# The first attention of an eight-core layer as one instruction stream: softmax on the diagonal blocks, head pairs in transposed form, and the neighbouring chunks' projections between them

**Profiler page.** One profiled execution on the slowest core, in us unless ns is written; L12 is line 12 of the kernel. 1 busy time (PEld: TensorE's weight loads), 2 busy tenths in 40 slices (PEclk: granted clock), 3 DMA queues, 4 the chain that ended last, 5 costly groups with the idle time before them and its releaser, 6 DMA issues.

```text
span 5995.8 us, 84184 instructions; the slowest of 8 cores (5853.0 to 5995.8 us)
## 1 busy us (share of the span) xinstructions
PE 4370.3 (73%) x27960; PEld 2356.2 (39%) x27960; DVE 2156.0 (36%) x5418; ACT 1627.8 (27%) x2821; POOL 772.8 (13%) x767
## 2 busy tenths in 40 slices
PE   0049888888952599898366778777787713999899
PEld 0024444444421477543123333333333312777343
DVE  0022333333237433344455443332323175223344
ACT  0001111111110133210035446648476601223100
POOL 0000000000003455211000000000000024444111
PEclk9997667777755799999566778778688855889788
DMA  9980000000035799466200000000000155887454
GB/s 125 114 196 29 29 14 16 29 29 29 15 106 195 242 315 311 174 222 215 44 29 1 29 29 29 1 29 1 29 1 15 35 212 195 278 278 237 162 189 175
DMA packets 151353, 660.11 MB, mean 110 GB/s; under 512 B 25032, under 2 KB 25288, under 8 KB 132576
## 3 DMA queue, kind: packets, MB, share of 16 engines
q0 software_dynamic: 101840, 440.36, 25.9%
q1 hardware_dynamic: 49104, 214.38, 10.0%
HBM read 574.80 MB, written 251.17 MB: 138 GB/s over the span
## 4 chain that ended last, share of the span: by engine, by line
PE 64%; DVE 11%; another core or an unknown queue 6%; issue 6%; ACT 6%; DMA 5%; DVEq 2%; POOL 1%; ACTq 0%; POOLq 0%; SPq 0%
PE pf L1199 9%; PE pf L1394 8%; PE pf L318 6%; PE pf L1572 6%; ACT b_PT L1759 5%; PE pf L1588 5%; PE pf L1213 5%; PE pf L331 4%; PE pf L1405 3%; PE pf L537 2%; PE pf L480 2%; DVE pf L1719 2%; PE pf L484 2%; PE pf L509 1%
## 5 line engine op out<-in xcount | busy, mean ns | idle before, releaser
L1759 ACT ACTIVATE b_PT<-pf,alibi_sb 128x512 bf16<-128x512 f32 (+2 forms) x1657 | 987.7, 677 | 429.2 <-PE pf L1572 250.3
L1588 PE MATMUL pf<-b_Vaug,b_PT 128*128 128x65 bf16 x5565 | 498.8, 210 | 354.0 <-ACT b_PT L1759 295.6
L1572 PE MATMUL pf<-b_QT,b_Kz 128*128 128x512 bf16 (+2 forms) x1657 | 710.0, 465 | 1.6 <-DVE b_Vaug L1706 1.2
L1588 PEld LDWEIGHTS pf<-b_Vaug,b_PT 128*128 128x128 bf16 x5565 | 337.3, 106 | 813.9 <-issue 807.4
L1199 PE MATMUL pf<-t_T,t_w 128*128 128x256 bf16 x4992 | 599.8, 285 | 3.8 <-ACT t_o L1252 3.8
L1719 DVE TENSOR_TENSOR pf<-pf,tri_bf 128x512 f32<-128x512 f32 (+2 forms) x512 | 308.9, 638 | 717.9 <-PE pf L1572 714.1
L1199 PEld LDWEIGHTS pf<-t_T,t_w 128*128 128x128 bf16 x4992 | 505.7, 102 | 80.1 <-issue 4.6
L1394 PE MATMUL pf<-c_T,f_sw 128*128 128x512 bf16 x2048 | 498.0, 410 | 34.8 <-DMA c_T<-xTs 32.6
L1142 POOL DMA_DIRECT2D r_w<-f_rw x2 | 1.8, 882 | 3345.9 <-SPq L243 3345.9
L1394 PEld LDWEIGHTS pf<-c_T,f_sw 128*128 128x128 bf16 x2048 | 212.0, 104 | 318.5 <-issue 200.7
L902 PE MATMUL pb<-idn_bf,r_n 128*128 128x128 bf16 x512 | 60.0, 309 | 357.8 <-DVE r_n L977 325.4
(11 more groups left out here) (271 smaller groups left out, 5985.7 us busy)
## 6 DMA issues: line engine op xcount, KB each, us to landing
r_x<-Xa SPq DMA_DIRECT2D x16, 2048.0 KB, 13.0
c_x<-Xa SPq DMA_DIRECT2D x16, 2048.0 KB, 10.1
xrows<-blank POOLq DMA_DIRECT2D x1, 19968.0 KB, 161.6
a_xf<-x SPq DMA_DIRECT2D x8, 2048.0 KB, 16.0
w13b<-fw POOLq DMA_DIRECT2D x8, 2048.0 KB, 49.4
Xa<-a_xout SPq DMA_DIRECT2D x8, 2048.0 KB, 9.3
xTs<-r_T SPq DMA_DIRECT2D x16, 1024.0 KB, 5.2
c_T<-xTs SPq DMA_DIRECT2D x16, 1024.0 KB, 10.7
```

The lines of the kernel that those rows point to most:

```text
L1572: t.matmul(pf[b][:, 0:qc], Kz[:, h // 4, 128 * kts[ki]:128 * kts[ki] + 128], QTb[:, s_, qi * qc:qi * qc + qc], start=True, stop=True, skip ...
L1588: i = t.matmul(pf[b][0:qw, 65 * qt:65 * qt + 65], PT[prob_no[c, ji, ki] % 4][:, 128 * qt:128 * qt + qw], Vb[:, kt, h // 4, :], start=(ki = ...
L1759: s.activation(PT[u % 4][:, 0:qc], pf[b][:, 0:qc], AF.Exp, bias=alibi_sb[:, col:col + 1]).then_inc(drained[b], 1)
```

**Old kernel.**

| what | value |
|---|---|
| time, median of 3 (lowest to highest) | 5959.43 us (5916.77 to 5973.51) |
| profiled execution: its time / span | 5997.34 us / 5995.8 us |
| busy over the span: TensorE / VectorE / ScalarE / GpSimd | 73% / 36% / 27% / 13% |
| first matmul | 360.21 us |
| end of the first attention, in the chain of waits | 1733.91 us |
| one chunk of the first attention (558.0 to 725.5 us) | 167.5 us |

**Computes.**

```python
BLOCK_SIZE, N_GLOBAL, H, D = 64, 8, 16, 64          # S = 4096, E = 1024
idx = jnp.arange(S); block_id = idx // BLOCK_SIZE
local = block_id[:, None] == block_id[None, :]
gp = np.linspace(0, S - 1, N_GLOBAL).astype(np.int64)
mask = local | is_global[:, None] | is_global[None, :]   # is_global: True at gp
q, k, v = (split_heads(x @ W + b) for W, b in ((Wq, bq), (Wk, bk), (Wv, bv)))
scores = jnp.where(mask, q k^T / sqrt(D), -inf)
out = softmax(scores) @ v
x = x_in + merge_heads(out) @ Wo + bo                # x in front of q, k, v is layernorm(x_in)
```

**Patch.** The order of the first attention becomes one list (order()) that TensorE, VectorE and ScalarE all walk through: heads are taken in pairs, and between the pairs stand the next chunk's projections, the strip and, behind the first pair, the next chunk's turn and the output of the chunk before.

- The scores of a pair fill two PSUM banks; two exponentials of 64 partitions take only the diagonal quarters, and the other quarters of the probabilities stay zero from the start. The masking matmuls go.
- The scores of all 16 heads against the 8 global keys are one group of matmuls a chunk (G: 128 rows, KgB is block-diagonal), with one exponential.
- Values: V with 64 columns of ones beside it is the stationary operand, the probabilities are the moving one, so that the result comes out turned (head dimension on partitions) with its denominator on the other 64 partitions. VectorE takes a reciprocal of 64 x 512 and multiplies 64 x 512, for each head. The per-head turns go.
- Q and K get their biases from ScalarE while leaving PSUM, V from VectorE, and the output's bias is added to the residual by GpSimd. The bias matmuls go. The score scale moves into the exponentials.
- The inverse root of the layer norm is computed on VectorE (bit trick and three Newton steps).
- The four attention weights are the first large loads of GpSimd's queue; one expert's cast follows each chunk's normalisation; xrows is cleared from DRAM behind the last cast.
- The residual stream uses three buffers, each loaded, normalised, added to and stored in place, in tiles of 128 rows.
- The tables of the second attention (tri, alibi) are loaded in that stage instead of at the start; the other stages keep their work.

```diff
         @block.gpsimd
         def _(g):
             g.dma_start(out=idn_bf[:], in_=idn_in[:, :]).then_inc(ld_consts, 16)
-            g.dma_start(out=tri_bf[:], in_=tri_in[:, :]).then_inc(ld_consts, 16)
-            g.dma_start(out=oh8_bf[:], in_=oh8_in[:, :]).then_inc(ld_consts, 16)
+            g.dma_start(out=oh_bf[:], in_=oh8_in[:, :]).then_inc(ld_consts, 16)
             g.dma_start(out=before_bf[:], in_=before_in[:, :]).then_inc(ld_consts, 16)
-            for i in range(4):
-                g.dma_start(out=brows[0:1, i, :],
-                            in_=abias[i].rearrange("(a d) -> a d", a=1)).then_inc(ld_consts, 16)
-            g.dma_start(out=brows[0:1, BR, 0:NEXP],
+            g.dma_start(out=rb_bf[0:1, 0:NEXP],
                         in_=f_rb.rearrange("(a d) -> a d", a=1)).then_inc(ld_consts, 16)
-            for e in range(NE):
-                if e >= 2:
-                    g.wait_ge(prestaged[e % 2], 32 * (e // 2))
-                to13, to2, r = (s13b, s2b, 128 * e) if e < NSH else (w13b, w2b, 128 * (e - NSH))
-                g.dma_start(out=to13[r:r + 128, :], in_=fw13[128 * e:128 * e + 128, :]).then_inc(prestaged[e % 2], 16)
-                g.dma_start(out=to2[r:r + 128, :], in_=fw2[128 * e:128 * e + 128, :]).then_inc(prestaged[e % 2], 16)
+                def order():
+                    out = [("ln", 0, "s01"), ("ln", 0, "s23"), ("ln", 0, "a01"), ("ln", 0, "a23")]
+                    out += [("T", 0, j) for j in range(NT)]
+                    for dc in range(8):
+                        out += [("Q", 0, dc), ("K", 0, dc)]
+                    out += [("V", 0, u) for u in range(8)]
+                    out += [("ln", 1, "s01"), ("ln", 1, "s23"), ("ln", 1, "a01"), ("ln", 1, "a23")]
+                    for c in range(NCH):
+                        more = c + 1 < NCH
+                        out += [("G", c), ("strip", c)]
+                        for p in range(8):
+                            out.append(("S", c, p))
+                            if p == 0:
+                                out.append(("stripx", c))
+                                if more:
+                                    out += [("T", c + 1, j) for j in range(NT)]
+                                if c:
+                                    out += [("out", c - 1, u) for u in range(8)]
+                            if p and more:
+                                out += [("Q", c + 1, p - 1), ("K", c + 1, p - 1), ("V", c + 1, p - 1)]
+                            if p == 7 and more:
+                                out += [("Q", c + 1, 7), ("K", c + 1, 7), ("V", c + 1, 7)]
+                            if p == 2:
+                                out.append(("stripT", c))
+                            if p == 4:
+                                out += [("stripo", c, 0), ("stripo", c, 1)]
+                            if p:
+                                out.append(("val", c, p - 1))
+                            if c + 2 < NCH and p >= 4:
+                                out.append(("ln", c + 2, ("s01", "s23", "a01", "a23")[p - 4]))
+                        out.append(("val", c, 7))
+                    return out + [("out", NCH - 1, u) for u in range(8)]
...
+                        elif kind == "G":
+                            for k in ("Q", "K"):
+                                b, n = fills.at[k, c, 7]
+                                t.wait_ge(drained[b], n + 1)
+                            b, n = fills.take(("G", c), spare())
+                            t.wait_ge(drained[b], n)
+                            for dc in range(8):
+                                i = t.matmul(pf[b][:, 0:CH], KgB[:, dc, :], QT[:, dc, :], start=(dc == 0),
+                                             stop=(dc == 7 and not globs[c]), skip_group_check=True)
+                            for g in globs[c]:
+                                blk0 = (gpos[g] - c * CH) // 64 * 64
+                                i = t.matmul(pf[b][:, blk0:blk0 + 64], oh_bf[0:1, 128 * g:128 * g + 128],
+                                             neg_bf[0:1, 0:64], start=False, stop=(g == globs[c][-1]),
+                                             skip_group_check=True)
+                            i.then_inc(filled[b], 1)
...
+                        elif kind == "S":
+                            p = u[0]
+                            b, n = fills.take(("S", c, p), 0)
+                            t.wait_ge(drained[b], n)
+                            for j in range(NT):
+                                for hi in range(2):
+                                    i = t.matmul(pf[hi][:, 128 * j:128 * j + 128],
+                                                 KT[64 * hi:64 * hi + 64, p, 128 * j:128 * j + 128],
+                                                 QT[64 * hi:64 * hi + 64, p, 128 * j:128 * j + 128],
+                                                 start=True, stop=True, skip_group_check=True)
+                            i.then_inc(filled[b], 1)
...
+                        elif kind == "val":
+                            p = u[0]
+                            sb_, sn = fills.at["S", c, p]
+                            t.wait_ge(drained[sb_], sn + 1)
+                            if p == 0:
+                                b, n = fills.at["G", c]
+                                t.wait_ge(drained[b], n + 1)
+                                b, n = fills.at["V", c, 7]
+                                t.wait_ge(drained[b], n + 1)
+                            for hi in range(2):
+                                b, n = fills.take(("O", c, 2 * p + hi), 2 + hi)
+                                t.wait_ge(drained[b], n)
+                                for j in range(NT):
+                                    t.matmul(pf[b][:, 128 * j:128 * j + 128], v_with_ones(c, j, 2 * p + hi),
+                                             PT[p % 2][:, hi, 128 * j:128 * j + 128], start=(j == 0), stop=False,
+                                             skip_group_check=True)
+                                t.matmul(pf[b][:, 0:CH], VgX[:, p, hi, :], Pg[:, :], start=False, stop=True,
+                                         skip_group_check=True).then_inc(filled[b], 1)
...
+                        elif kind == "val":
+                            p = u[0]
+                            for hi in range(2):
+                                b, n = fills.at["O", c, 2 * p + hi]
+                                v.wait_ge(filled[b], n + 1)
+                                v.reciprocal(rec[64 * hi:64 * hi + 64, :], pf[b][64 - 64 * hi:128 - 64 * hi, 0:CH])
+                            v.drain()
+                            for hi in range(2):
+                                b, n = fills.at["O", c, 2 * p + hi]
+                                v.tensor_tensor(catT[64 * hi:64 * hi + 64, p, :], pf[b][64 * hi:64 * hi + 64, 0:CH],
+                                                rec[64 * hi:64 * hi + 64, :], ALU.mult).then_inc(drained[b], 1)
+                            v.drain()
+                            if p == 7:
+                                for g in globs[c]:
+                                    v.tensor_copy(saved[:, :, g], catT[:, :, gpos[g] - c * CH])
+                                v.drain().then_inc(saved_v, 1)
...
+                        elif kind == "S":
+                            p = u[0]
+                            b, n = fills.at["S", c, p]
+                            s.wait_ge(filled[b], n + 1)
+                            to = PT[p % 2][:, :, :].rearrange("p a (j b q) -> p a j b q", j=NT, b=2)
+                            src = pa[:, 0:2, :].rearrange("p a (j b q) -> p a j b q", j=NT, b=2)
+                            if c or p >= 2:
+                                pc, pp = (c, p - 2) if p >= 2 else (c - 1, p + 6)
+                                ob, on = fills.at["O", pc, 2 * pp + 1]
+                                s.wait_ge(filled[ob], on + 1)
+                            s.activation(to[0:64, :, :, 0, :], src[0:64, :, :, 0, :], AF.Exp, scale=SCALE)
+                            s.activation(to[64:128, :, :, 1, :], src[64:128, :, :, 1, :], AF.Exp, scale=SCALE)
+                            s.drain().then_inc(drained[b], 1)
...
+                    for i in range(4):
+                        g.dma_start(out=wa[:, i, :, :],
+                                    in_=aw[i].rearrange("(a p) o -> p a o", p=128)).then_inc(ld_aw, 16)
+                    g.dma_start(out=bqk[:, :, :].rearrange("p a c -> p (a c)"), in_=bqk_in[:, :]).then_inc(ld_ab, 16)
+                    for i in (0, 1):
+                        g.dma_start(out=bvo[:, i, :], in_=abias[i].rearrange("(a d) -> a d", a=1)
+                                    .to_broadcast([128, D])).then_inc(ld_ab, 16)
+                    g.dma_start(out=sel[:, :], in_=sel_in[:, :]).then_inc(ld_ab, 16)
+                    g.wait_ge(ld_ab, 16 * 4)
+
+                    def cast(e):
+                        if e >= 2:
```

(130 more changed lines are left out.)

640 lines of the change are left out of this document (327 added, 313 removed).

**Effect.** The edit saved 10.0% of the run time.

The changed kernel takes 5388.7 us in the median (5318.51 to 5594.52 us, 3 runs), against 5959.43 us. The ratio is 0.9005, with a 95% interval of 0.8691 to 0.9319. Single executions scatter by several per cent with the clock that whole dies are granted, so the times given for the experiments are those of undisturbed executions, and sizes are read from stretches of the traces that this did not touch.

The account below looks back on a forecast made before the run. VectorE, with its reciprocals, was taken as the first attention's new limit: eight chunks at 122 us, 150 us of start and first projections and 40 of tail make about 1,165 instead of 1,734 us; 5959 - 569 = 5390 us, between 5220 and 5570.

Parts of the forecast that it names:

- the tail: End of the first attention, after the eight chunks: 40 us, with the clearing of xrows ending about there too.
- The way to slower: First attention's reciprocals at 20 ns an element, 10 us each: chunk over 200 us, kernel about 6020 us; slower 0.03.

**Why the prediction was right.**

The main cause of the measured outcome, 5959 to 5389 us, is a first attention that ends at 1144 us instead of 1734. The 590 us of the stage consist of three pieces: 281 of the start and 386 of the new stream, less some 78 that the clearing of xrows takes back.

- **The start: 281 us.** The weights stand ahead of the ten casts, so the first matmul that needs them comes at 80 us instead of 360. In the kernel before with this alone, the first matmul moved by 281 us too, but the stage by 223: the rest of the casts, then beside the second chunk, held up one load of x by 56 us. In the kernel after, with one cast to a chunk, VectorE waits for no load of x in the loop. Of what is left of the start, 37 us lie between the weights and the first projection (79.6 to 116.4 us), since the first chunk's layer norm waits until 82.5 us for a small load behind the weights; no run tried it without that wait.
- **The loop: 386 us.** A chunk takes 113.0 instead of 167.5 us, and the last one, which has no next projections beside it, less. With the old order of GpSimd's queue the chunk of the new stream was also 113 us, and the stage still ended 386 us earlier than in the kernel before.
- **Paid back: 75 to 80 us.** The clearing, now behind the last cast, slowed the last output and the rows read back (57 us instead of 33), and then held the stage for 56 us in which no engine computed. With the clearing cut into eight pieces between the loads of x, the stage ended 75 to 79 us earlier on six of the eight cores, with the same 113 us a chunk (34 to 39 us earlier on the other two, where the granted clock was lower and the chunk longer).

Part of what was paid back is the change's own doing: it also moved the source of the zeros from bf16 in SBUF to float32 in DRAM, and while the clearing had the DMA engines to itself it moved 104 GB/s from there, against 338 in the kernel before (rows in the last section). By these rates 20.4 MB take 197 us instead of 60. As an estimate, the clearing, which landed at 1141 us, would with the old source have landed near 1004 us, before the last output (1031 us). No run tried it.

Step by step:

- I priced the start by 8 MB at 127 GB/s, for a first matmul near 90 us. It came at 80 us, but the terms are partly luck: up to then 15 MB moved, at 193 GB/s, since loads of x ran beside the weights. Nearly twice the bytes at one and a half times the rate gave about the time I had.
- I took a reciprocal of 512 elements for about 3 us, worked out from one of 4 elements, and VectorE for the new limit. Right: it takes 3.36 us, five times a multiplication of the same size (0.69), and with a multiply-add in its place a chunk fell from 113 to 80 us and the kernel by 211 us. The Trainium skill's page "VectorE: DVE Perf Modes" (section "First, the fixed hardware budget") states that the reciprocal is an iterative divide with a repeat count of 8. The trace shows no factor of 8 in time: against the multiplication the ratio is 4.9.
- I gave VectorE 84 us of work and 24 of idle time a chunk, 108 in all. It has 91.4 and 21.6, which makes 113: the sum was 5 us short, mostly by the reciprocals.
- I gave TensorE alone 95 us a chunk. It needs 80, as the run without reciprocals shows, with TensorE 93% busy at a granted clock of 1.00. The term was too large by 15 us, and had no effect, since VectorE was the limit.
- I added 14 us a chunk for lowered clock and for loads of x that collide with the casts, 122 us in all. This was wrong: from the first chunk to the last, VectorE never waits for a load of x, and a chunk takes 113 us with and without casts beside it. The clock is lowered (0.86), but in time that TensorE has to spare. I also gave the last chunk the full length. The eight chunks took 872 us up to the last output, not 976; the start and the first projections 159, not 150. Together my loop ended at 1126 us, and the real one at 1031.
- I gave 40 us to the tail and let the clearing end "about there too", at no cost. It did end about there (1141 us), but as the thing that the stage waited for. This was the other wrong term: the tail takes 33 us by itself and 113 with the clearing beside and behind it.
- The two errors, 95 us too much for the loop and 73 too little for the end, largely cancel: 1165 us predicted for the stage, 1144 measured. The total of 5390 us is nearer to the measured 5389 than its terms deserve: in part it is luck.
- The way to slower, a reciprocal at 20 ns an element, did not come about: 3355 ns for 512 are 6.6 ns.

**What to carry to other kernels.**

Look at what stands ahead of the first load in a queue: here 30 MB of casts that nobody needed yet cost the start 281 us, more than one and a half of its chunks. When a stage gets shorter, list what else must end before the next one, and when it can start: a clearing that was free in a stage of 1734 us cost 75 to 80 us in one of 1144. Of the three places tried for it, only pieces that stay clear of the loads and stores the loop waits for made it free again. Ask also what such a transfer costs by itself when its source is changed: here that tripled its time. A reciprocal by element is a large operation; a form with 128 times as many of them in each lane (512 instead of 4 for each head) can move the limit to VectorE although it relieves TensorE.

**What the runs showed of the hardware that I had not expected.**

- The clearing of the same 20 MB moved 338 GB/s from bf16 in SBUF (kernel before, core 3, first row) and 104 GB/s from float32 in DRAM (kernel after with the clearing put early, core 7, second row), with the DMA engines busy throughout and nothing else of size in flight; the last two columns are the share of the DMA engines and GB/s. Whether the type or the place of the source does it, no run separates.

```profile
365.00:418.00 53.00, 40.35 (x230) 17.66 (x229) 19.37 (x44) 4.00 (x8) 0.00 (x0) 0.90 1.02 338
```

```profile
120.00:250.00 130.00, 105.63 (x551) 48.80 (x550) 78.51 (x87) 33.60 (x52) 9.35 (x6) 0.89 1.05 104
```

- The cost of a large transfer is not only its own time: what it puts off collides later. With the clearing early, three experts' casts (9 MB) ran one behind the other until 372 us. Stores of 512 KB beside them took 74 us to land instead of 18, and a load of x that waits for these stores reached VectorE 40 us late, and 83 us late where the reciprocals were also replaced. The Trainium skill's page "DMA: Bandwidth & Descriptors" (section "Queues, rings and completion order") says that each DMA engine takes turns between the queues that have work, a packet at a time. That SyncE's stores and GpSimd's casts went on side by side (2.0 and 7.1 MB from 297 to 372 us) fits that; why the stores got no larger share, no run shows.
- With the reciprocals replaced, TensorE's granted clock in three chunks rose from 0.86 to between 0.96 and 1.00 (full speed is 2.4 GHz), with the same matmuls: in the kernel after, TensorE stands up to 11.5 us at a time for VectorE.
